# Moving the row stores of six normalized tiles, and reordering the first loads, in an attention and feed-forward kernel on 8 cores

## The diff under test

Three things are changed. The row stores of tiles 2 to 7 leave ScalarE's queue and are issued on SyncE's queue in one run, after the keys of tile 7 and the transposed load of tile 1's rows, which is when the second product begins; ScalarE issues only the loads of x, where it did before. Waits on the store counters are lowered to fit. Among the first loads, `bk` is issued behind the second quarter of Wk and the first chunk of tile 1's x behind the fourth. And the casts of Wk's last quarter (`cast_w(3)`) are placed ahead of the statistics of tile 1's first chunk, on VectorE and on ScalarE.

```diff
--- before.py
+++ after.py
@@ -517,15 +517,13 @@
             e.wait_ge(v_nb, n - 7)
             if u == 0 and t >= 6:
                 e.wait_ge(p_g, 8)
-                e.wait_ge(d_ls[t % 2], 48)
+                e.wait_ge(d_ls[t % 2], 16)
             e.activation(sub(ln_tm[slot(t)], u), sub(xa[t % 2], u), AF.Identity,
                          bias=nbt[:, u:u + 1], scale=rst[:, u:u + 1]).then_inc(a_ln, 1)
 
-        def move_x(t):
-            e.wait_ge(a_ln, 4 * t - 4)
-            if t + 2 < NT:
-                e.dma_start(out=subs(xa[t % 2]), in_=rows(x_d[t + 2])).then_inc(d_xa[t % 2], 16)
-            e.dma_start(out=rows(ln1_d[t]), in_=subs(ln_tm[slot(t)])).then_inc(d_ls[t % 2], 16)
+        def load_x(t):
+            e.wait_ge(a_ln, 4 * t - 12)
+            e.dma_start(out=subs(xa[t % 2]), in_=rows(x_d[t])).then_inc(d_xa[t % 2], 16)
 
         def relu_k(t, u):
             e.wait_ge(v_k, keyed(t, u))
@@ -564,8 +562,8 @@
         turned(0, 3)
         cast_w(1)
         cast_w(2)
+        cast_w(3)
         rstd1(4)
-        cast_w(3)
         turned(1, 0)
         rstd1(5)
         relu_k(0, 0)
@@ -586,15 +584,15 @@
             evict_g(i)
             norm1(8 + i)
             if i % 4 == 3:
-                move_x(2 + i // 4)
+                load_x(4 + i // 4)
         for c in range(24):
             if 3 <= c < 19:
                 rstd1(13 + c)
             relu_k(2 + c // 4, c % 4)
             if 3 <= c < 19:
                 norm1(13 + c)
-                if c % 4 == 2:
-                    move_x((13 + c) // 4)
+                if c in (6, 10):
+                    load_x((21 + c) // 4)
 
         def evict_q(t, j):
             e.wait_ge(p_q, 8 * t + j + 1)
@@ -822,10 +820,9 @@
             evict_quarter(0, qd)
             evict_quarter(1, qd)
             evict_quarter(2, qd)
-            if qd == 2:
-                sums1(1, 0)
             cast_w(qd + 1)
             evict_quarter(3, qd)
+        sums1(1, 0)
         norm1(1, 0)
         evict_quarter(0, 3)
         sums1(1, 1)
@@ -1019,12 +1016,11 @@
         load_k(0)
         load_x(0, 2)
         load_x(0, 3)
+        load_k(1)
         e.dma_start(out=bk_b[:], in_=bc_d[:, 0:1024]).then_inc(d_bk, 16)
-        load_k(1)
         load_k(2)
-        load_x(1, 0)
         load_k(3)
-        for u in range(1, 4):
+        for u in range(4):
             load_x(1, u)
         e.wait_ge(v_ln, 4)
         e.wait_ge(d_xp[1][2], 16)
@@ -1043,11 +1039,15 @@
                             in_=sub(ln_tm[slot(t)], u), transpose=True
                             ).then_inc(d_tr[t % 2][u], 16)
         e.wait_ge(p_k, keyed(6, 3))
-        e.wait_ge(d_ls[0], 64)
+        e.wait_ge(d_ls[0], 16)
         e.dma_start(out=chunks(ln1[0]), in_=ln1_d[0], transpose=True).then_inc(d_l1[0], 16)
         e.wait_ge(p_k, keyed(7, 3))
+        e.wait_ge(d_ls[1], 16)
+        e.dma_start(out=chunks(ln1[1]), in_=ln1_d[1], transpose=True).then_inc(d_l1[1], 16)
+        for t in range(2, NT):
+            e.dma_start(out=rows(ln1_d[t]), in_=rows_sb(ln_tm[slot(t)])).then_inc(d_ls[t % 2], 16)
+        e.wait_ge(d_ls[0], 64)
         e.wait_ge(d_ls[1], 64)
-        e.dma_start(out=chunks(ln1[1]), in_=ln1_d[1], transpose=True).then_inc(d_l1[1], 16)
         e.wait_ge(p_g, 16)
         e.wait_ge(g_ks, 32)
         e.dma_start(out=bo_b[:], in_=bc_d[:, 2048:3072]).then_inc(d_bo, 16)
```

## The computation

```python
q = relu(heads(ln(x) @ Wq + bq));  k = relu(heads(ln(x) @ Wk + bk))
v = heads(ln(x) @ Wv + bv);        u = ln(x) @ Wu + bu
kv = abs_clamp(einsum('bhnd,bhne->bhde', k, v))        # magnitude 0.01 to 100
out = einsum('bhnd,bhde->bhne', q, kv)
x = x + (u * (layernorm(out) * ln_w + ln_b)) @ Wo + bo
z = ln(x)
# lt: tokens 1 to 16 of z; m1, m2: outer products of its even and odd rows
h = gelu(z @ W1.T + scale * z @ m1.T + b1)
x = x + h @ W2.T + scale * h @ m2.T + b2
```

## The kernel as it stood

| | |
|---|---|
| three executions | 1532.64, 1710.95, 1772.67 us |
| the profiled execution, its own time | 1532.81 us |
| its span (slowest core; all cores) | 1531.3 us (1524.1 to 1531.3) |
| granted TensorE clock, mean of each core | 0.995 to 0.998 |
| TensorE matmul (PE) busy | 1499.0 us, 98% |
| VectorE (DVE) busy | 551.3 us, 36% |
| ScalarE (ACT) busy | 462.2 us, 30% |
| chain of waits that ended last, by engine | PE 88%, DMA 5%, DVE 3%, issue 2%, ACT 1% |
| that chain, by line | PE L383 29%, PE L375 25%, PE L247 13%, PE L315 7%, PE L470 6%, PE L290 5% |
| DMA | 158.60 MB, mean 104 GB/s |

### Its profile

How to read it: one execution, slowest core, us unless ns; L and a number is a source line. 1 busy time by engine, 2 the same in 40 slices (tenths; PEclk the granted TensorE clock), 3 DMA queues, 4 the chain that set the end, 5 groups by cost and what they waited for, 6 DMA issues and landing times.

```text
span 1531.3 us, 19212 instructions; the slowest of 8 cores (1524.1 to 1531.3 us)
## 1 busy us (share of the span) xinstructions
PE 1499.0 (98%) x6943; PEld 688.3 (45%) x7080; DVE 551.3 (36%) x909; ACT 462.2 (30%) x693; POOL 82.5 (5%) x59
## 2 busy tenths in 40 slices
PE   7998999999999999999999999999999999999999
PEld 4443444444444444444444444444444444444444
DVE  5665311486668877779510100100101101100101
ACT  3765201443754435451130140130230220320310
POOL 0544400000000000000000000000000000000000
PEclk9998999999999999999999999999999999999999
DMA  8789761845745347699402202201211110101101
GB/s 264 210 218 220 155 117 51 183 129 145 195 144 150 108 117 179 156 219 174 108 38 56 83 1 61 76 9 54 76 28 42 69 36 35 69 12 38 63 14 42
DMA packets 131515, 158.60 MB, mean 104 GB/s; under 512 B 94048, under 2 KB 94048, under 8 KB 128352
## 3 DMA queue, kind: packets, MB, share of 16 engines
q1 hardware_dynamic: 123264, 117.52, 27.0%
q0 software_dynamic: 2880, 25.17, 9.6%
q10 hardware_dynamic: 5280, 14.68, 3.3%
HBM read 109.12 MB, written 50.33 MB: 104 GB/s over the span
## 4 chain that ended last, share of the span: by engine, by line
PE 88%; DMA 5%; DVE 3%; issue 2%; ACT 1%; SPq 1%; ACTq 0%; DVEq 0%; POOL 0%; POOLq 0%
PE psum L383 29%; PE psum L375 25%; PE psum L247 13%; PE psum L315 7%; PE psum L470 6%; PE psum L290 5%; DMA w<-w1t 2%; DMA ln<-ln_tm 1%; PE psum L364 1%; DMA w<-w2t 1%; PE psum L356 1%; PE psum L347 1%; PE psum L275 1%; DMA xa<-x 1%; DVE w L987 1%
## 5 line engine op out<-in xcount | busy, mean ns | idle before, releaser
L383 PE MATMUL psum<-w,h_sb 128*128 128x512 bf16 x2008 | 441.2, 379 | 3.4 <-DVE w L987 1.2
L375 PE MATMUL psum<-l3c,w 128*128 128x512 bf16 x2007 | 441.3, 379 | 2.5 <-ACT h_sb L680 0.3
L680 ACT ACTIVATE h_sb<-psum,cf 128x512 bf16<-128x512 f32 x256 | 175.2, 687 | 651.4 <-PE psum L375 651.4
L383 PEld LDWEIGHTS psum<-w,h_sb 128*128 128x128 bf16 x2048 | 200.3, 98 | 243.1 <-issue 1.7
L375 PEld LDWEIGHTS psum<-l3c,w 128*128 128x128 bf16 x2048 | 200.3, 98 | 242.2 <-issue 0.8
L1005 DVE TENSOR_TENSOR outc<-psum,x_sb 128x512 f32<-128x512 f32 x64 | 43.9, 691 | 629.3 <-PE psum L383 628.2
L470 PE MATMUL psum<-wo_sb,prod 128*128 128x512 bf16 x504 | 116.1, 379 | 2.4 <-ACT ub L639 1.4
L247 PE MATMUL psum<-ln,wu_sb 128*128 128x512 bf16 x499 | 117.6, 379 | 0.7
L247 PE MATMUL psum<-ln,wq_sb 128*128 128x512 bf16 x500 | 112.3, 379 | 0.6
L315 PE MATMUL psum<-keys,ln_tm 128*128 128x512 bf16 x501 | 110.1, 379 | 0.6
L290 PE MATMUL psum<-wk_sb,ln 128*128 128x512 bf16 x439 | 101.5, 391 | 7.2 <-DMA ln<-ln_tm 6.4
(11 more groups left out here) (88 smaller groups left out, 769.1 us busy)
## 6 DMA issues: line engine op xcount, KB each, us to landing
x_sb<-x_d SPq DMA_DIRECT2D x8, 2048.0 KB, 9.8
out<-outc SPq DMA_DIRECT2D x64, 256.0 KB, 2.0
xa<-x ACTq DMA_DIRECT2D x4, 2048.0 KB, 11.2
xr<-x SPq DMA_DIRECT2D x4, 2048.0 KB, 13.5
x_sb<-x SPq DMA_DIRECT2D x4, 2048.0 KB, 16.2
w<-w1t POOLq DMA_DIRECT2D x8, 1024.0 KB, 10.1
x_d<-xr SPq DMA_DIRECT2D x4, 2048.0 KB, 7.1
ln_d<-lnb SPq DMA_DIRECT2D x8, 1024.0 KB, 6.1
```

Source lines behind the costliest of these rows:

```text
L375: mm = e.matmul(b, w[:, k * 512 + (jc % 4) * 128:k * 512 + (jc % 4 + 1) * 128], ch(l3c[t % 2], k), start=(k == 0), stop=(k == 7), skip_gro ...
L383: return e.matmul(bank(b), h_sb[:, jc * T + u * 128:jc * T + (u + 1) * 128], w2_sb[jc // 4][:, (jc % 4) * D + hf * 512:(jc % 4) * D + (hf ...
L680: e.activation(h_sb[:, jc * T:(jc + 1) * T], bank(bank_of[("h", t, jc)]), AF.Gelu, bias=b1s[:, jc:jc + 1]).then_inc(a_h, 1)
```

## On the chip

The kernel now needs 0.6% less time.

The changed kernel took 1526.18 us (median of six executions, 1524.9 to 1527.61). Against the kernel before the ratio is 0.994, with a 95% interval of 0.9921 to 0.9959: 0.6% or about 9 us faster. The profiled execution took 1526.42 us, its slowest core spans 1524.9 us, and the mean over the cores fell from 1528.4 to 1521.9 us.

A forecast was written before the change was run, and what follows sets the result against it. TensorE, busy for 98% of the span, was taken to bound the kernel. From 1532.8 us, 8 us for the keys of tiles 2 to 7 and 0.5 us for the start came off, giving 1524 us, range 1516 to 1535.

The forecast's parts named there:

- a megabyte less ahead of the longer wait of core 0: Keys of tiles 2 to 7: removing one 1 MB row store saves 4 us, about the longer wait's 4.2 us.
- the clock loss behind the two waits of core 0: Keys of tiles 2 to 7: granted clock of 0.52 to 0.78 after two chunk waits costs about 5.1 us more.
- 9 to 10 us for core 0: Keys of tiles 2 to 7: longer wait and its clock loss (4.2 + 3.4 us) gone, half of the shorter, 2 us.
- The step that failed: the start: First loads and casts before the first product: reordering them counted as 0.5 us gained.
- `bk`'s half microsecond: At the start: bk, behind 1 MB of Wk, may hold the first evictions for half a microsecond.
- the 1.4 us of the cast: At the start: moving 1.28 us of statistics from ahead of Wk's last-quarter cast frees about 1.4 us of TensorE's 1.9 us wait.
- The stores' new place: Under the second product: DMA engines used 11% from 220 us, so the stores' 6 MB fit and nothing waits.
- The danger that the prediction saw: Six stores issued at once delay weight and row loads; query product waits 10 us for Wq, 1543 us; slower by over 2%: 0.03.

## Review

### Why the prediction was right, and where it was off

**The main cause.** The change made the kernel faster because six row stores of 1 MB each no longer share the DMA engines with the transposed chunks that TensorE waits for. With the stores alone moved the ratio to the kernel before was 0.9942 (0.991 to 0.9973), the same as the 0.994 of the whole change; with the start alone reordered it was 0.9978 (0.9944 to 1.0012). In the stretch of the keys of tiles 2 to 7 the mean over the cores fell from 90.5 to 84.2 us: 3.8 us less of waits (4.9 to 1.1) and 2.5 us less through the lower clock behind them.

**It is the bytes, not the instruction.** The prediction held that a megabyte less ahead of the longer wait of core 0 is worth about the 4.2 us of that wait. With ScalarE still issuing a DMA at each of the six places, but of 16 KB, the keys took 84.0 us; with half of each store there 85.9 us; with the whole stores 90.5 us; with the whole stores issued later, 5 to 17 us behind the load of x, 89.7 us. The step was right in kind, and after the change core 0 has one wait of 1.0 us left. But bytes alone don't give the price: with the stores queued on SyncE behind the chunks of their tile, four cores lost nothing (83.9 to 84.2 us) and four took 88.8 to 91.6 us, one of each pair of neighbouring cores. What decides within a pair is not settled, nor whether the stores would do the same harm with no load of x in flight, since none of these runs keeps the two apart.

**Where the delay sits.** SyncE issues the transposed chunks one after the other. Issuing one takes it 1.2 us at the least; on core 0 the longest took 10.5 us before the change and 5.5 us after it, and the slowest chunk landed 15.8 us after its issue before, 10.5 us after. So a chunk can be late for two reasons, its own transfer and the issue of the one ahead of it.

**The page that bears on it.** The Trainium skill, in "DMA: Bandwidth & Descriptors", section "Queues, rings and completion order", states that every DMA engine takes turns between the queues with work, a packet at a time. By that rule a store on ScalarE's queue takes turns with a chunk on SyncE's, and the traces agree: with the stores gone the median landing of a chunk fell from 6.0 to 3.6 us on core 0 (5.9 to 3.8 us as mean of the cores), though both kernels issue the chunks from the same queue. The traces can't tell turns between queues from any other way of sharing.

**The clock.** The prediction put the clock loss behind the two waits of core 0 at 5.1 us, which with the 6.4 us of waits made 11.5 us. The shortest stretch of keys on any core is 82.88 us, with no wait in it; core 0 took 94.41 us before, 11.5 us more. So the sum was right, by two small errors that cancel: core 0 waited for 6.8 us with all its short waits, and the clock took 4.7 us, as the 5.1 us also price microseconds in which TensorE idled. Behind these waits the granted clock had been 0.52 to 0.78, and it is 1.00 after the change. But not every wait has this price. With the stores issued later, core 0 waited twice for a chunk (first line: 5.5 us in all, the longer 3.2) and its clock stayed at 1.00 (second line, 80 to 170 us):

```profile
PE psum L291 <- DMA ln<-ln_tm: 5.5, 2, 3.2
80.00:170.00 90.00, 84.10 (x384) 37.92 (x390) 55.93 (x112) 53.41 (x77) 47.70 (x23) 1.00 0.89 210
```

It needed 89.0 us for the keys, only 0.6 us more than 82.9 and the waits.

**The size, and some luck in it.** The prediction took 9 to 10 us for core 0 and, since the slowest core may wait elsewhere, 8 us for the time. Core 0 won 10.3 us in the keys (94.41 to 84.07), the mean over the cores 6.3 us, since cores 3 and 5 had waited for only 2.9 and 2.1 us before. The time is that of the slowest core, and the changed kernel has less scatter: the slowest core was 6.2 us above the mean of the cores before (mean of 25 executions) and 2.6 us after (six; 3.8 us in seven executions with the stores alone moved). That is how 6.1 us in the mean span become 9 us in the time. The forecast had no term for this scatter, so its 8 us met the 9 us in part by luck. And 1526.18 us lies 2.2 us above the forecast 1524 us because the forecast started from one execution of 1532.8 us, below the median of 1534.6 us in the 25: from 1532.8 us the fall is 6.6 us and not the 8.5 us forecast.

**The step that failed: the start.** The prediction counted 0.5 us gained there: 1.4 us from casting Wk's last quarter ahead of the statistics of tile 1, less a turning of tile 1's first chunk that comes no earlier, and less half a microsecond for `bk`. The first product starts at 52.7 us instead of 51.9 us as mean of the cores, at 52.1 us with the start alone reordered; no gain there, and a loss within the scatter. The traces show both halves. TensorE's waits on core 3 before:

```profile
31.92 0.60 PE L275 MATMUL psum<-wk_sb,ln 128*128 128x256 bf16 x4 [1.90 <-DVE wk_sb L778]
32.95 1.47 PE L275 MATMUL psum<-wk_sb,ln 128*128 128x256 bf16 x12 [0.44 <-ACT wk_sb L544]
```

and three lines of VectorE's and TensorE's timeline on core 3 after:

```profile
22.32 1.09 DVE L785 TENSOR_TENSOR keys<-psum,bk_b 128x256 bf16<-128x256 f32 x3 [2.65 <-DMA bk_b<-cst_bc]
...
32.27 1.91 PE L275 MATMUL psum<-wk_sb,ln 128*128 128x256 bf16 x16 [0.41 <-DVE wk_sb L776]
...
35.82 0.61 PE L259 MATMUL psum<-ident,ln_tm 128*128 128x128 bf16 x8 [1.64 <-DVE ln_tm L763]
```

TensorE's wait for the last quarter did shrink, from 1.90 to 0.41 us, and one of 0.44 us behind it is gone. But the turning of tile 1's first chunk then waited 1.64 us, since its statistics come later. On all eight cores it waits 1.64 us or more in every trace with the start reordered; in the kernel before seven cores don't wait there and one waits 0.8 us. And `bk`, now behind 1 MB of Wk, held VectorE's first evictions for 2.65 us and with them the next cast; on the other cores this was 0 to 3.5 us, 1.7 us as mean of the eight. So two terms were mis-sized: `bk`'s half microsecond, and the 1.4 us of the cast, of which 0.3 us are left when the next wait is counted. How much each of the three edits costs was not tried alone, and whether the start as a whole gains or loses a few tenths is not shown: the cores' mean span was 0.6 us shorter with the start alone reordered than before (1527.4 against 1528.0 us), within the scatter.

**The stores' new place.** The prediction said that nothing waits there, as the DMA engines were used to only 11% from 220 us. The second product takes 86.0 us on every core, before and after, so TensorE loses nothing there. But the stores are issued from 173 us on, and the engines had been used to 83% from 175 to 220 us on core 0. The stores do hold other transfers back: here they are in the trace after the change, 155 to 262 us, beside Wq:

```profile
ln_d<-ln_tm SPq DMA_DIRECT2D x6, 1024.0 KB, 41.1
...
wq_sb<-wq POOLq DMA_DIRECT2D x1, 2048.0 KB, 22.8
```

On the same core Wq had landed in 14.0 us before. The danger that the prediction saw, a query product that waits for Wq, did not come: in this trace the DMA engines are idle from 240 to 253 us, and the first query matmul starts at 253.4 us.

### What to carry to other kernels

When a matmul waits for a transfer, count what else is on the DMA engines in those microseconds, and move what nobody needs yet to a stretch where TensorE has all its operands. Look at the clock behind such a wait before pricing it: here it added 4.7 us to 6.8 us of waits on core 0, 2.8 us to 4.9 us as mean of the cores, and nearly nothing (0.6 us) to 5.5 us of waits in another run. A wait removed in a chain of short steps on two engines is mostly handed to the next step, so follow the chain one step further before counting it. And compare the mean over the cores beside the slowest one: a forecast made on one core says nothing of the scatter.

### What the runs showed of the hardware

The cost of extra DMA traffic wasn't fixed by its bytes: with equal bytes the cores of one execution differed between 83.9 and 91.6 us for the same stretch, and it was one of each pair of neighbouring cores that lost. Nor was later in the phase milder: the same stores, issued 5 to 17 us behind the load of x instead of half a microsecond, gave single waits up to 9.0 us. The issue of a transposed chunk took SyncE 1.2 us at the least, up to 10.5 us beside the stores and up to 5.6 us without them. The scatter between the cores shrank with the traffic, from 6.2 to 2.6 us between the slowest core and the mean.
